# Rest rows of one output block added late, onto a copy in PSUM; block sums and remainders reordered

**Profile.** The page is one execution under the profiler, slowest core; times in us unless marked ns, Lnnn a source line. Parts: engine busy times, 40 slices in busy tenths (PEclk is TensorE's granted clock), DMA queues, the critical chain, the costliest instruction groups (busy, mean ns, idle before and its releaser), DMA issues.

```text
span 396.8 us, 4742 instructions
## 1 busy us (share of the span) xinstructions
PE 393.2 (99%) x1798; PEld 321.2 (81%) x1798; DVE 346.4 (87%) x346; ACT 196.8 (50%) x202; POOL 14.0 (4%) x36
## 2 busy tenths in 40 slices
PE   8999999999999999999999999999999999999997
PEld 6888888888888888878888888888788888888865
DVE  3999999999999999999995699999789851899805
ACT  5565555744485443444334864344433447833410
POOL 1000042041000000000000000000000000000000
PEclk9999999999999999999999999999999999999999
DMA  8999979999976767766607799887567777774000
GB/s 269 394 398 400 395 258 359 324 278 224 338 253 232 235 241 258 254 210 232 232 0 251 234 348 375 317 303 241 197 232 252 231 233 250 239 245 134 0 2 1
DMA packets 30678, 97.90 MB, mean 247 GB/s; under 512 B 3928, under 2 KB 10080, under 8 KB 25216
## 3 DMA queue, kind: packets, MB, share of 16 engines
q1 hardware_dynamic: 29392, 95.18, 69.4%
q0 software_dynamic: 976, 2.17, 1.8%
q10 hardware_dynamic: 288, 0.26, 0.3%
HBM read 96.86 MB, written 0.00 MB: 244 GB/s over the span
## 4 chain that ended last, share of the span: by engine, by line
PE 99%; DVE 0%; issue 0%; DVEq 0%
PE sums L589 96%; PE sums L718 1%; PE sums L688 1%; PE sums L680 0%; PE sums L697 0%; PE sums L705 0%; PE sums L713 0%; DVE res L521 0%; DVE hid L515 0%; DVE idle L524 0%; DVEq L520 0%
## 5 line engine op out<-in xcount | busy, mean ns | idle before, releaser
L589 PE MATMUL sums<-x_hi,w_hi 128*128 128x512 f32 x560 | 172.6, 390 | 0.0
L589 PE MATMUL sums<-x_hi,w_lo 128*128 128x512 f32 x560 | 171.9, 389 | 0.0
L589 PEld LDWEIGHTS sums<-x_hi,w_hi 128*128 128x128 f32 x560 | 105.0, 188 | 22.6 <-issue 0.5
L589 PEld LDWEIGHTS sums<-x_hi,w_lo 128*128 128x128 f32 x560 | 105.1, 188 | 21.8
L589 PE MATMUL sums<-x_lo_home,w_hi 128*128 128x512 f32 x384 | 118.4, 389 | 0.0
L359 ACT ACTIVATE x_hi<-xs 128x2048 fp32r<-128x2048 f32 x58 | 110.8, 1911 | 4.2 <-DVE xs L483 3.2
L354 ACT ACTIVATE w_hi<-ws 128x512 fp32r<-128x512 f32 x58 | 36.8, 635 | 143.1 <-PE sums L589 136.4
L492 DVE TENSOR_TENSOR x_lo_home<-xs,x_hi 128x2048 fp32r<-128x2048 f32 x40 | 91.4, 2286 | 5.9 <-ACT x_hi L359 5.9
L589 PEld LDWEIGHTS sums<-x_lo_home,w_hi 128*128 128x128 f32 x384 | 72.0, 188 | 15.1
L489 DVE TENSOR_TENSOR w_lo<-ws,w_hi 128x512 fp32r<-128x512 f32 x58 | 39.8, 686 | 12.5 <-ACT w_hi L354 12.5
L476 DVE TENSOR_TENSOR xs<-xs 128x2048 f32<-128x2048 f32 x20 | 45.7, 2283 | 0.1
(11 more groups left out here) (70 smaller groups left out, 167.7 us busy)
## 6 DMA issues: line engine op xcount, KB each, us to landing
xs<-x_p SPq DMA_DIRECT2D x40, 1024.0 KB, 5.8
xs<-x_p SPq DMA_DIRECT2D x56, 512.0 KB, 6.9
ws<-w_p SPq DMA_DIRECT2D x56, 256.0 KB, 3.7
ws<-w_p SPq DMA_DIRECT2D x44, 128.0 KB, 4.9
open_x<-x_p SPq DMA_DIRECT2D x3, 512.0 KB, 6.3
xr_raw<-x_rest POOLq DMA_DIRECT2D x1, 1024.0 KB, 8.5
stm_all<-stm SPq DMA_DIRECT2D x1, 1024.0 KB, 8.4
open_x<-x_p SPq DMA_DIRECT2D x2, 256.0 KB, 4.4
```

What stands on the lines that cost most here:

```text
L589: return nc.tensor.matmul(sums[:, bank, :], w[:, m * P:(m + 1) * P], x[:, c * BANK:(c + 1) * BANK], start=start, stop=stop, skip_group_che ...
```

**Timings so far.**

| | before |
|---|---|
| median of three runs (lowest to highest) | 399.62 us (398.83 to 399.72) |
| profiled execution, its own time | 398.62 us |
| its span in the profile | 396.8 us |
| TensorE matmul (PE) busy | 393.2 us, 99% of the span |
| TensorE weight load (PEld) busy | 321.2 us, 81% |
| VectorE (DVE) busy | 346.4 us, 87% |
| ScalarE (ACT) busy | 196.8 us, 50% |
| chain that ended last | PE 99%, of which the large products 96% |
| waits of PE on other engines, in total | 1.3 us, all in the closing layers |

**Task.**

```python
w = jnp.einsum('bpf,mf->bpm', features, W_ft) + b_ft   # (1024, 2, 5128) x (512, 5128)
accumulator = stm * w
l1_x = jnp.clip(accumulator, 0.0, 1.0).reshape(features.shape[0], -1)
l2_x = jnp.clip(l1_x @ W1.T + b1, 0.0, 1.0)            # 32 units
return l2_x @ W2.T + b2                                # 1 unit
```

**Patch.** C22's rest rows no longer go into the product of pass 1 and come off again in pass 2. In the last pass ScalarE copies the combined C22 into banks 4 to 7, TensorE adds C22's set there after step 63, and VectorE scales C22 out of PSUM. Four sets are left; that of C11 moves from the closing to the same place. The negated weights are gone. The sums, scalings and clips of C12, C21 and C22 are spread over steps 60 to 66. At steps 39 to 42 VectorE takes the remainders of a step ahead of the sums of the next.

```diff
 (ScalarE)
+            def seed_again(b):
+                sc.wait_ge(c_sum, 4)
+                sc.wait_ge(drained, 16 + b + 1)
+                nc.scalar.activation(sums[:, b, :], c_all[3][:, (b - 4) * BANK:(b - 3) * BANK], ACT.Copy)\
+                    .then_inc(seeded, 1)
...
+                if g == 3 * K_PAIRS + 5:
+                    for b in range(4, 8):
+                        seed_again(b)
                 round_step(g)
...
 (VectorE)
-            def scale(block_, h, m, summed):
+            def scale(block_, h, m, src, summed):
...
-                nc.vector.tensor_tensor(c_all[block_][:, cols], c_all[block_][:, cols],
-                                        stm_all[:, h, :], ALU.mult).then_inc(c_sum, 1)
+                nc.vector.tensor_tensor(c_all[block_][:, cols], src, stm_all[:, h, :], ALU.mult)\
+                    .then_inc(c_sum, 1)
...
             for g in range(OPEN, STEPS):
+                low_first = TURN - 1 <= g < TURN + 3
+                if low_first:
+                    low_step(g)
                 if g + 1 < STEPS:
                     sums_of(g + 1)
-                if g == 13:
-                    dve.wait_ge(rest_loaded, 16 * 2)
-                    nc.vector.tensor_scalar(wr_raw[:, 2, :], wr_raw[:, 1, :], -1.0, None, ALU.mult)\
-                        .then_inc(rest_signed, 1)
-                low_step(g)
+                if not low_first:
+                    low_step(g)
...
-                    if g == TURN + 14 + m:
-                        scale(3, 1, m, m + 3)
-                if g == TURN + 17:
-                    clip(3, 6)
+                    if g == fourth:
+                        combine(1, m, xs[:, OUT + m, :], 20)
+                    if g == fourth + 1:
+                        scale(1, 1, m, c_all[1][:, cols], m + 5)
+                    if g == fourth + 3:
+                        combine(2, m, xs[:, OUT + 2 + m, :], 24)
+                    if g == fourth + 4:
+                        scale(2, 0, m, c_all[2][:, cols], m + 9)
                 if g == fourth + 2:
+                    clip(1, 8)
+                if g == fourth + 5:
+                    clip(2, 12)
+                    dve.wait_ge(rest_full, 1)
                     for m in range(2):
-                        combine(1, m, xs[:, OUT + m, :], 24)
-                if g == fourth + 3:
-                    for m in range(2):
-                        scale(1, 1, m, m + 7)
-                    clip(1, 10)
-                if g == fourth + 4:
-                    for m in range(2):
-                        combine(2, m, xs[:, OUT + 2 + m, :], 24)
-                if g == fourth + 5:
-                    for m in range(2):
-                        scale(2, 0, m, m + 11)
-                    clip(2, 14)
+                        scale(3, 1, m, sums[:, 4 + 2 * m:6 + 2 * m, :].rearrange("p b n -> p (b n)"), 12)
+                if g == fourth + 6:
+                    clip(3, 14)
...
 (TensorE)
                 step(g)
-                if g == K_PAIRS + 9:
+                if g == TURN + 9:
                     pe.wait_ge(rest_ready, 16 * REST_DMAS)
-                    rest_rows(4, 1, 1)
-                if g == TURN + 9:
                     rest_rows(0, 0, 1)
                     rest_rows(4, 1, 0)
-                    rest_rows(4, 2, 1)
+                if g == PASSES * K_PAIRS + 3:
+                    pe.wait_ge(seeded, 8)
+                    rest_rows(4, 1, 1).then_inc(rest_full, 1)
+                    rest_rows(0, 0, 0)
...
-            pe.wait_ge(drained, 24)
-            pe.wait_ge(act_ready, 2)
+            pe.wait_ge(act_ready, 3)
             first_layer(0, 1, 1, 0, True, False)
             first_layer(0, 1, 3, 1, False, True).then_inc(l1_full, 1)
-            pe.wait_ge(act_ready, 3)
             first_layer(1, 0, 2, 1, True, True).then_inc(l1_full, 1)
-            rest_rows(0, 0, 0)
             closing()
```

More of the change, by code:

```diff
@@ L101, in feature_net @@
         xr_raw = sb("xr_raw", [P, 2, COLS], at=c_at)
-        wr_raw = sb("wr_raw", [P, 3, MH], at=c_at + 8 * COLS)
+        wr_raw = sb("wr_raw", [P, 2, MH], at=c_at + 8 * COLS)
         xr_low = sb("xr_low", [P, 2, COLS], F32R, at=c_at)
-        wr_low = sb("wr_low", [P, 3, MH], F32R, at=c_at + 8 * COLS)
+        wr_low = sb("wr_low", [P, 2, MH], F32R, at=c_at + 8 * COLS)
         xr_at = place[0]
@@ L107, in feature_net @@
         open_w = sb("open_w", [P, STAGED, MH], at=xr_at)
-        wr = sb("wr", [P, 3, MH], F32R)
+        wr = sb("wr", [P, 2, MH], F32R)
         stm_at = xs_at + 4 * (TST + 4) * COLS
@@ L148, in feature_net @@
         rest_hi = sem("rest_hi")
-        rest_signed = sem("rest_signed")
         rest_low = sem("rest_low")
         rest_ready = sem("rest_ready")
+        rest_full = sem("rest_full")
         const_zeroed = sem("const_zeroed")
@@ L300, in _ @@
             pool.dma_start(xr_raw[:, :, :], x_rest).then_inc(rest_loaded, 16)
-            pool.dma_start(wr_raw[:, 0:2, :], w_rest).then_inc(rest_loaded, 16)
+            pool.dma_start(wr_raw[:, :, :], w_rest).then_inc(rest_loaded, 16)
             pool.dma_start(w1_sb[:, :, :], w1_t).then_inc(head_loaded, 16)
@@ L400, in _ @@
                 if g == 14:
-                    sc.wait_ge(rest_signed, 1)
+                    sc.wait_ge(rest_loaded, 16 * 2)
                     nc.scalar.activation(wr[:, :, :], wr_raw[:, :, :], ACT.Copy).then_inc(rest_hi, 1)
                 if g == 15:
-                    sc.wait_ge(rest_loaded, 16 * 2)
                     nc.scalar.activation(xr[:, :, :], xr_raw[:, :, :], ACT.Copy).then_inc(rest_hi, 1)
@@ L679, in rest_rows @@
                         q = 32 * (m * 2 + c)
-                        nc.tensor.matmul(sums[:, bank + m * 2 + c, :], wr[q:q + 32, w_block, m * P:(m + 1) * P],
-                                         xr[q:q + 32, h, c * BANK:(c + 1) * BANK], start=False, stop=False,
-                                         skip_group_check=True)
+                        mm = nc.tensor.matmul(sums[:, bank + m * 2 + c, :],
+                                              wr[q:q + 32, w_block, m * P:(m + 1) * P],
+                                              xr[q:q + 32, h, c * BANK:(c + 1) * BANK], start=False, stop=False,
+                                              skip_group_check=True)
+                return mm
             def first_layer(n, h, block_, mg, start, stop):
```

**Effect.** The kernel needs nearly the same time, 0.16% less.

The changed kernel took 398.51 us, the median of 22 executions (398.18 to 399.67), against 399.14 (398.45 to 400.13) for the kernel before over as many: a ratio of 0.9984, with an interval of 0.9977 to 0.9990. The profiled execution took 398.55 us; the one of the kernel before, with 398.62, was 0.5 us quicker than its median, so the two profiled executions differ by far less than the medians do.

A forecast was written before the change was run, and what follows sets the result against it. The prediction took TensorE to bound the kernel: 399.62 us, less 0.5 for one set fewer, plus 0.1 for a wait at the turn, gives 399.2 us, in a range of 398.4 to 400.4.

The forecast's parts named there:

- TensorE bounds the kernel: Whole kernel: matmuls follow at about 0.227 us nearly without a gap; only fewer matmuls or a new TensorE wait change the time.
- one set less saves 0.5 us: TensorE's stream: a set of four 32-row matmuls costs about 0.5 us, so four sets instead of five save 0.5 us.
- the set moved from the closing: Last pass: the set moved there from the closing was to cost what it cost before.
- the copy into PSUM, the scaling out of it and the spread block sums: ScalarE and VectorE: estimated to stay about 1 us or more ahead of each step, so worth nothing.
- push the drains by 0.45 to 1.35 us: Turn, steps 39 to 42: remainders taken first delay the drains by this much; TensorE waits 0 to 0.55 us, taken as 0.1.
- the new order removes no wait that TensorE shows: Steps 39 to 42: the reorder takes away no visible TensorE wait, but puts the differences of x behind the remainders.
- the starting point: Time of the kernel before from which the forecast was summed: 399.62 us.
- The worst case: Turn: VectorE's idle time is absent, remainders push the drains by 3 us, TensorE waits about 2.4, time 401.5 us.
- the 0.79 us of slack: Turn, kernel before: second bank free at 223.62 us, needed by TensorE at about 224.41.

**Why the prediction was right, and where it was not.**

The main cause of the measured 0.63 us is that TensorE spends less time at the sets of small 32-row matmuls, 0.47 us less by the profiles. A group of such sets between large matmuls costs about 0.43 us once and about 0.23 us for each set in it: 0.66 us for one set, 0.88 for two, 1.13 for three, 1.58 for five, all read from the starts of the matmuls around them. Before, sets stood after step 29 (one), after step 49 (three) and in the closing (one, 0.44 us there), 2.23 us; after, two and two, 1.76 us. The 0.47 us between them is what the stream, the stretch from the second pair of large matmuls to the second layer, lost in the profiles (387.23 us to 386.77). The other 0.16 us stay open (below).

The four matmuls of a set run side by side: in the set after step 29 they start within 0.01 us of each other, and a further set in a group adds only 0.23 us, where four full matmuls would take 4 x 0.227 = 0.91 us. So what costs is, by these sums, going over to them and back. The weight loads of the trace show it: elsewhere they run beneath the matmul ahead, but here their engine idles 0.35 us ahead of a group and 0.25 to 0.37 behind it, as in these rows of the kernel before at the set after step 29:

```profile
169.20 0.19 PEld L680 LDWEIGHTS sums<-xr,wr 32*128 32x128 f32 x4 [0.35 <-issue]
169.64 0.30 PEld L589 LDWEIGHTS sums<-x_hi,w_hi 128*128 128x128 f32 x2 [0.25 <-issue]
```

The Trainium skill, TensorEngine Tiling (Array Packing), Key Properties, says that changing the tiling mode drains TensorE; these idle times agree with it.

Point by point:

- That TensorE bounds the kernel, so that only matmuls or a new wait can change the time, held in every run.
- That one set less saves 0.5 us came out in its sum (0.47 in the trace) by luck, for the step under it was wrong: it priced a set at about 0.5 us wherever it stands, and said that the set moved from the closing would cost in the last pass what it cost before. It had read only the first large matmul behind the set, which comes 0.54 us late; the next ones come later still, 0.66 in all. A set costs 0.66 us alone, 0.44 in the closing and about 0.23 beside another. What happened is 0.66 saved after step 29, 0.25 at the group of three, 0.44 in the closing, and 0.88 spent on the new group of two. That grouping decides is shown by the changed kernel with its last two sets taken apart by a step, four sets in three groups: it took 399.13 us, level with the kernel before (399.18), and its stream 387.24 us, 0.47 more than that of the changed kernel. The kernel before with all five sets put in one group (its results lack the rest rows of C22 and have C11's in C12) took 398.52, 0.66 us under it, with no set removed. Its one profile shows the group at 1.58 us, but also a wait at step 41 that takes 0.48 of the 0.65 us saved back, so there the size of the gain rests on the medians alone.
- That the copy into PSUM, the scaling out of it and the spread block sums are worth nothing agrees with the profile: no wait of TensorE in the last pass.
- That the new order at steps 39 to 42, the remainders of a step ahead of the sums of the next, would push the drains by 0.45 to 1.35 us did not happen in the profile: they began 1.58 us ahead of step 40 before and 1.52 after. VectorE idled 1.06 us for step 40's load of w and 3.07 us for its load of x, and the 2.98 us of step 39's remainder fitted in. The mechanism is real all the same: with the new order alone, in an execution where that load was late, the drains began 0.76 us ahead of step 40, 0.82 later than before, and TensorE lost about 0.23 us.
- That the new order removes no wait that TensorE shows was true of that one trace and too little. The remainder of step 41 was done at 229.80, TensorE's weight load for it was due at about 229.85, and it stood behind a load. In the old order the changed kernel showed a TensorE wait at step 39, 0.95 us by the starts of the matmuls, where the load ahead of it came 1.2 us later than before; the five sets in one group showed one of 0.48 at step 41. With the load of step 42 held back the old order took 401.42 us and the new one 398.37. The missed step is to have taken one execution's landing times for all of them, and to have asked only what the sets give, not whether the turn is ready for a TensorE that comes 0.66 us earlier.
- That the time would be 399.2 us, in a range of 398.4 to 400.4: the measured 398.51 lies just inside. Of the 0.69 us between, 0.48 is the starting point, 399.62 as the median of three executions and 399.14 as that of 22; the forecast change was 0.4 us and the measured one 0.63.
- The worst case, 401.5 us with the drains pushed by 3 us, fell with the idle time of VectorE that it needed to be absent. Its sum is a little high too: 3 us less the 0.79 us of slack that the prediction itself read makes a wait of 2.2, not 2.4.

What the new order brings with the loads as they are stays open in size. The medians give 0.13 us to the new order alone (ratio 1.0000, 0.9991 to 1.0009) and 0.34 to the change without it (0.9995, 0.9985 to 1.0006), where the sets account for 0.47; both intervals are wider than the difference. That it takes TensorE's wait at step 41 off the load is shown by the load held back (401.42 us against 398.37); at step 39 it is one profile against another, with 0.95 us lost in the old order and 0.23, at step 40, in the new one, where the load was nearly as late. The two profiled executions in the old order and without the set after step 29 lost 0.95 and 0.48 us at the turn, against the 0.47 and 0.65 that their sets had saved. This makes it likely that the new order guards the gain of the sets; one profile each does not show how often. The 0.16 us between 0.47 and 0.63 may be its share, the start of the program (the second pair of large matmuls began at 6.33 us before and at 6.75 after) or noise.

**What to carry to other kernels.**

Price a small-tile matmul by where it stands, from the start of the pair of large matmuls ahead to the start of the third pair behind, less three times the usual pitch; then put such matmuls together, as grouping them may be worth as much as removing one. Where an engine works in program order, put what the bounding engine needs next ahead of what waits for a load. Slack of a few tenths of a us in one profile is no slack if a load stands in front of it: here the same load landed up to 1.8 us apart in two profiled executions.

**What the runs showed of the hardware.**

Sets of four 32-row matmuls cost 0.66, 0.88, 1.13 and 1.58 us as groups of one, two, three and five between full matmuls, close to a straight line of 0.43 + 0.23 a set. The first pair behind the set after step 29 is followed 0.11 us later than the usual pitch, and the one behind it 0.02 later.

The idle time in square brackets is less than what a wait costs TensorE: 0.24, 0.71 and 2.22 us of idle time went with 0.48, 0.95 and 2.46 us lost by the starts of the matmuls, since at other times each overlaps the next.

The load of x of step 40, issued at 208.18 us in the changed kernel and at 208.28 in the same kernel in the old order, had landed at about 213.50 and 215.29. In the kernel before it was issued at 208.42 and had landed at about 214.06, though TensorE's step 39 was due at nearly the same time in both old-order profiles (218.74 and about 218.60).
